# A recommendation tower: four u banks, one mixed bank, squares turned in place, and unused products in the first steps

**Trace summary.** One profiled execution on the slowest core, in us unless ns is written; L12 is line 12 of the kernel. 1 busy time (PEld: TensorE's weight loads), 2 busy tenths in 40 slices (PEclk: granted clock), 3 DMA queues, 4 the chain that ended last, 5 costly groups with the idle time before them and its releaser, 6 DMA issues.

```text
span 194.1 us, 5540 instructions
## 1 busy us (share of the span) xinstructions
PE 154.2 (79%) x2144; PEld 119.9 (62%) x2144; DVE 126.1 (65%) x294; ACT 100.6 (52%) x416; POOL 102.0 (53%) x108
## 2 busy tenths in 40 slices
PE   0265898998776788995999899866989991598994
PEld 0253787445556677554799767665978651494873
DVE  2632965598897885488877877877897688700300
ACT  3013455466776555367854766857557752303152
POOL 1777777777777777777777777878200000000000
PEclk9995555899996555799669999969999999579999
DMA  4533617411111111111011101111000000000000
GB/s 96 165 88 57 269 30 279 148 31 32 27 30 27 29 23 30 27 32 27 25 25 30 32 21 30 26 25 29 19 3 0 3 0 3 0 0 0 3 0 0
DMA packets 5302, 8.37 MB, mean 43 GB/s; under 512 B 2400, under 2 KB 3100, under 8 KB 5021
## 3 DMA queue, kind: packets, MB, share of 16 engines
q0 software_dynamic: 3328, 3.41, 8.0%
q1 hardware_dynamic: 1949, 4.61, 7.3%
HBM read 8.01 MB, written 0.00 MB: 41 GB/s over the span
## 4 chain that ended last, share of the span: by engine, by line
PE 44%; DVE 20%; issue 13%; ACT 11%; POOL 8%; DMA 3%; SPq 0%; DVEq 0%; ACTq 0%
POOL emb L295 8%; PE ps_y L383 7%; PE ps_p L429 6%; PE ps_u L371 6%; DVE y_var L814 5%; PE ps_z L397 5%; DVE rows L824 4%; PE ps_p L411 4%; ACT u_sq L578 3%; DVE y L807 3%; PE ps_p L440 3%; PE ps_u L360 3%; PE ps_y L411 2%; ACT y_sq L592 2%; DVE y_rstd L818 2%
## 5 line engine op out<-in xcount | busy, mean ns | idle before, releaser
L295 POOL DMA_INDIRECT emb<-tbl,idx x104 | 101.8, 979 | 35.1 <-issue 30.8
L383 PE MATMUL ps_y<-wsi,u_norm 64*128 64x96 f32 (+3 forms) x512 | 39.5, 304 | 0.0
L383 PEld LDWEIGHTS ps_y<-wsi,u_norm 64*128 64x128 f32 x512 | 38.8, 228 | 0.8 <-DVE u_norm L799 0.8
L807 DVE SCALAR_TENSOR_TENSOR y<-ps_y,vec,shift 128x512 f32<-128x512 f32 x32 | 23.9, 747 | 13.3 <-PE ps_y L383 13.1
L578 ACT ACTIVATE u_sq<-ps_u 128x128 f32<-128x128 f32 x104 | 27.8, 291 | 0.1
L572 ACT COPY emb_t<-ps_u 128x256 f32<-128x256 f32 (+1 forms) x32 | 10.7, 333 | 33.0 <-PE ps_u L371 23.2
L360 PE MATMUL ps_u<-identity,emb 128*128 128x128 f32 x52 | 13.8, 334 | 15.6 <-issue 12.0
L592 ACT ACTIVATE y_sq<-y 128x512 f32<-128x512 f32 x32 | 20.0, 624 | 11.6 <-DVE y L807 11.5
L397 PE MATMUL ps_z<-rows 128*32 128x33 f32 x1024 | 16.7, 213 | 11.0 <-DVE rows L824 11.0
L371 PE MATMUL ps_u<-ws_c,emb_t 64*128 64x128 f32 x208 | 24.3, 351 | 0.0
L814 DVE TENSOR_REDUCE y_var<-y_sq 128x16 f32<-128x512 f32 x32 | 21.7, 679 | 2.4 <-ACT y_sq L592 2.4
(11 more groups left out here) (105 smaller groups left out, 168.4 us busy)
## 6 DMA issues: line engine op xcount, KB each, us to landing
emb<-tbl,idx POOLq DMA_INDIRECT x104, 2.4
wl<-wl_chunks SPq DMA_DIRECT2D x1, 1280.0 KB
w_top<-w SPq DMA_DIRECT2D x1, 1280.0 KB, 6.2
dense<-dense_t SPq DMA_DIRECT2D x1, 512.0 KB, 4.4
w_top<-w SPq DMA_DIRECT2D x1, 512.0 KB, 3.6
pick<-picks SPq DMA_DIRECT2D x1, 255.0 KB, 2.6
wsi_raw<-wsi_rows SPq DMA_DIRECT2D x1, 208.0 KB, 2.5
wd<-wd_t SPq DMA_DIRECT2D x1, 128.0 KB, 2.5
```

What stands on the lines that cost most here:

```text
L295: pool.indirect_dma_start(emb[:, k, :], None, tbl, bass.IndirectOffsetOnAxis(ap=idx[:, g:g + 1], axis=0),).then_inc(gathered[q], 16)
L383: mm = nc.tensor.matmul(ps_y[:, g % 2, w, lo:hi], u_norm[rows_of, tile, :], wsi[rows_of, tt, b0:b1, :], start=(n == 0), stop=(n == len(par ...
L807: nc.vector.scalar_tensor_tensor(y[:, g % 2, :, :].rearrange("e (w b) p -> e w (b p)", w=2), y_bank(g), col("gs"), shift[:, :, :].rearrang ...
```

**Starting point.**

| what | value |
|---|---|
| median of the runs | 195.98 us |
| the profiled execution, its span | 195.89 us, 194.1 us |
| busy share PE, DVE, ACT, POOL | 79%, 65%, 52%, 53% |
| mean granted TensorE clock | 0.851 |
| clock in 15 to 33 us, 60 to 80 us, 165 to 170 us | 0.50 to 0.53, 0.50, 0.54 |
| one y shift, square, sum, scale (L807, L592, L814, L824) | 747, 624, 679, 692 ns |
| one copy of gathers (L572), mean | 333 ns |

**Reference program.**

```python
x = layer_norm(dense_t @ Wd.T, gd, bd)
y = layer_norm(jnp.einsum('bnd,ed->bne', sparse_t, Ws), gs, bs)
y = jnp.einsum('bne,pn->bep', y, Wsi)
y = jnp.swapaxes(layer_norm(y, gsi, bsi), 1, 2)
T = jnp.concatenate([x[:, None, :], y], axis=1)
Z = jnp.einsum('bnd,bmd->bnm', T, T)
z = layer_norm(Z[:, TRIL_I, TRIL_J] @ Wl.T, gl, bl)      # the first 384 of 512 are used
h = jnp.concatenate([z, r_dense_t], axis=1)
h = jnp.maximum(h @ W_top1 + b_top1, 0.0)
h = jnp.maximum(h @ W_top2 + b_top2, 0.0)
out = h @ W_top3
```

**Modification.** The lag between turning a group and mixing it falls from two steps to one, and the pair products follow one step later. For that there are four banks for u (two sets used in turn, with the turned tiles in one half), and one pair of banks for the mixed y in place of two. The turn of z on VectorE is done in four parts and writes the ten 8 x 8 squares in their final layout, so the copies of the packing are gone. The stages behind a round move between a turn and a projection on TensorE, and use the bank `ps_p`. Those of the last round are cut into parts: each chunk is passed on when it is ready, and VectorE shares the scale and relu work with ScalarE. In steps 0 to 7, one or two 512-column products, whose output nobody reads, stand ahead of the next turn.

```diff
-MIX = 2
-PAIR = MIX + 1
+MIX = 1
+PAIR = 2
+WARM = {0: 2, 1: 2, 2: 1, 3: 1, 4: 1, 5: 1, 6: 1, 7: 1}
+Z_ORDER = 3, 2, "sums", 1, 0
+Z_READY = 5, 5, 4, 4, 3
+TURN_Z = {GROUPS + 1: Z_ORDER[:3], GROUPS + 2: Z_ORDER[3:]}
+TURN_PAIRS = {GROUPS + 2: (4,), GROUPS + 3: (0, 1, 2, 3)}
+LATE_TURNS = (4,), (2, 3), (0, 1)
+LAYER = {GROUPS + 4: (4, 2), GROUPS + 5: (3, 0, 1)}
+STATS = GROUPS + 5
 TURN_L = STATS + 1
 TOP1 = {TURN_L + 1: (0, 1), TURN_L + 2: (2, 3)}
+RELU1 = TURN_L + 2
+TOP2 = RELU1 + 1
...
-        ps_u = ps("ps_u", [128, 2, GT, E])
-        ps_y = ps("ps_y", [128, 2, 2, 512])
+        ps_u = ps("ps_u", [128, 2, 2, GT, E])
+        ps_y = ps("ps_y", [128, 2, 512])
...
             def project(g):
                 pe.wait_ge(emb_copied, g + 1)
-                wait(pe, u_scaled, g)
...
             def mix_features(g):
                 pe.wait_ge(u_scaled, g + 1)
-                wait(pe, y_shifted, g - 1)
+                wait(pe, y_shifted, g)
...
+            def keep_warm(g, n):
+                wait(pe, u_scaled, g - 1)
+                for _ in range(n):
+                    nc.tensor.matmul(ps_u[:, g % 2, 1, :, :].rearrange("p k e -> p (k e)"), identity[:, :], dense[:, 0, :],
+                                     start=True, stop=True)
+
+            def step(s):                      # TensorE
+                turn_gathers(s)
+                other_stages(s)
+                project(s)
+                if live(s - MIX):
+                    mix_features(s - MIX)
+                if live(s - PAIR):
+                    pairs(s - PAIR)
...
+            for s in range(STEPS - 1):
                 step(s)
+                keep_warm(s + 1, WARM.get(s, 0))
+            s = STEPS - 1
+            turn_gathers(s)
+            mix_features(s - 1)
+            project(s)
+            pairs(s - 2)
+            other_stages(s)
+            mix_features(s)
+            pairs(s - 1)
+            other_stages(s + 1)
+            late_top1_dense((0, 1))
+            pairs(s)
+            other_stages(s + 2)
+            for n, chunks in enumerate(LATE_TURNS[:2]):
+                turn_pairs(LAST, chunks, late_turn_bank(n))
+            pe.wait_ge(zt_copied, len(TURN_PAIRS) * LAST + 1)
+            interaction_layer(LAST, LATE_TURNS[0], ps_y[:, 1, :])
             pe.wait_ge(h2_ready, LAST)
+            turn_pairs(LAST, LATE_TURNS[2], late_turn_bank(2))
+            for n, chunks in enumerate(LATE_TURNS[1:]):
+                pe.wait_ge(zt_copied, len(TURN_PAIRS) * LAST + n + 2)
+                interaction_layer(LAST, chunks, ps_y[:, 1, :])
+            late_top1_dense((2, 3))
             output(0, BT * LAST)
+            pe.wait_ge(out_copied, 1)
+            late_turn_layer()
+            late_top1()
+            late_top2()
...
             def step(s):                      # ScalarE
                 if live(s):
                     copy_gathers(s)
...
-                if live(s - 1):
-                    square_u(s - 1)
-                    root_u(s - 1)
+                if live(s):
+                    square_u(s)
+                    root_u(s)
+                if due(s, RELU1) and live(s):
+                    relu1(round_at(s, RELU1))
+                if live(s - MIX):
+                    square_y(s - MIX)
...
                 if live(s - MIX):
                     root_y(s - MIX)
...
+            def turn_z(r, part):              # VectorE
...
+                if part == "sums":
+                    nc.vector.transpose(z_of_sums(), z_raw[:, :, 0])
+                    at = 64 * SQUARES.index((2, 2)) + 24
+                    nc.vector.tensor_copy(z[:, at:at + 2], x_sum[:, r, :]).then_inc(z_ready, 1)
                 else:
+                    nc.vector.transpose(z_rows(part), z_raw[:, :, 1 + 8 * part:9 + 8 * part].rearrange(
+                        "p b j -> p j b")).then_inc(z_ready, 1)
...
             def step(s):
+                if live(s - MIX):
+                    shift_y(s - MIX)
+                if live(s):
+                    invert_u(s)
+                    scale_u(s)
+                if live(s - MIX):
+                    sum_y(s - MIX)
                 if due(s, STATS):
                     stats_l(round_at(s, STATS), ps_p[:, :])
+                for r, parts in due_of(s, TURN_Z):
+                    for part in parts:
+                        turn_z(r, part)
                 if live(s - MIX):
+                    invert_y(s - MIX)
+                    scale_y(s - MIX)
```

More of the change, by code:

```diff
@@ L38 @@
 TOPK = (USED + DD) // 128
-MIX = 2
-PAIR = MIX + 1
+MIX = 1
+PAIR = 2
 STEPS = ROUNDS * GROUPS
[L44 to L47, removed]
+LAST = ROUNDS - 1
+WARM = {0: 2, 1: 2, 2: 1, 3: 1, 4: 1, 5: 1, 6: 1, 7: 1}
+SQUARES = [(jb, ib) for jb in range(P // 8) for ib in range(jb, P // 8)]
+Z_AT = [SQUARES.index((jb, jb)) - jb for jb in range(P // 8)]
+Z_ORDER = 3, 2, "sums", 1, 0
+Z_PARTS = len(Z_ORDER)
+Z_READY = 5, 5, 4, 4, 3
[3 more added lines that the diff above has]
+LAYER = {GROUPS + 4: (4, 2), GROUPS + 5: (3, 0, 1)}
+FIRST, FINAL = LATE_TURNS[0][0], LATE_TURNS[-1][-1]
+STATS = GROUPS + 5
 TURN_L = STATS + 1
 TOP1 = {TURN_L + 1: (0, 1), TURN_L + 2: (2, 3)}
[L50 to L53, removed]
+RELU1 = TURN_L + 2
+TOP2 = RELU1 + 1
 def group_tiles(q):
@@ L195, in dlrm_tower @@
             sem(n) for n in ("y_mm", "y_shifted", "y_squared", "y_summed", "y_root", "y_inv", "y_scaled"))
-        x_placed, z_mm, z_copied, sx_copied, z_ready, z_squared, z_packed = (
-            sem(n) for n in ("x_placed", "z_mm", "z_copied", "sx_copied", "z_ready", "z_squared", "z_packed"))
+        x_placed, z_mm, z_copied, z_ready = (sem(n) for n in ("x_placed", "z_mm", "z_copied", "z_ready"))
         z_turned, zt_copied, l_mm, l_stat, l_aggr, l_root, l_inv, l_scaled, l_turned, lt_ready = (
@@ L200, in dlrm_tower @@
                              "l_turned", "lt_ready"))
-        late_h1_mm, late_h1_ready, late_h2_mm, late_h2_ready = (
-            sem(n) for n in ("late_h1_mm", "late_h1_ready", "late_h2_mm", "late_h2_ready"))
         h1_mm, h1_ready, h2_mm, h2_ready, out_mm, out_copied, stored = (
             sem(n) for n in ("h1_mm", "h1_ready", "h2_mm", "h2_ready", "out_mm", "out_copied", "stored"))
+        lt_part = [sem(f"lt_part{c}") for c in range(USED // 128)]
+        late_h1_mm, late_h2_mm = sem("late_h1_mm"), sem("late_h2_mm")
+        h1_part = [sem(f"h1_part{c}") for c in range(H1 // 128)]
+        h2_part = [sem(f"h2_part{c}") for c in range(H2 // 128)]
         def wait(eng, s, n):
@@ L370, in project @@
                         rows_of = slice(D * half, D * (half + 1))
-                        mm = nc.tensor.matmul(ps_u[:, half, i, :], emb_t[rows_of, g % 2, i, :], ws_c[rows_of, :],
+                        mm = nc.tensor.matmul(ps_u[:, g % 2, half, i, :], emb_t[rows_of, g % 2, i, :], ws_c[rows_of, :],
                                               start=True, stop=True)
@@ L401, in turn_pairs @@
             def turn_pairs(r, chunks, bank):
-                pe.wait_ge(z_packed, len(Z_PACKS) * r + z_pack_of(chunks[-1]) + 1)
+                pe.wait_ge(z_ready, Z_PARTS * r + max(Z_READY[c] for c in chunks))
                 for i, c in enumerate(chunks):
-                    mm = nc.tensor.transpose(bank[:, BT * i:BT * (i + 1)], z_pack[:, 128 * c:128 * (c + 1)], identity[:, :])
+                    mm = nc.tensor.transpose(bank[:, BT * i:BT * (i + 1)], z[:, 128 * c:128 * (c + 1)], identity[:, :])
                 mm.then_inc(z_turned, 1)
@@ L408, in interaction_layer @@
                 for c in chunks:
-                    if c == 0:
+                    if c == FIRST:
                         pe.wait_ge(wl_scaled, CHUNKS)
-                    mm = nc.tensor.matmul(bank, z_t[:, c, :], wl[:, c, :], start=(c == 0), stop=(c == CHUNKS - 1))
-                if chunks[-1] == CHUNKS - 1:
+                    mm = nc.tensor.matmul(bank, z_t[:, c, :], wl[:, c, :], start=(c == FIRST), stop=(c == FINAL))
+                if chunks[-1] == FINAL:
                     mm.then_inc(l_mm, 1)
@@ L419, in turn_layer, with late_turn_layer @@
                 mm.then_inc(l_turned, 1)
+            def late_turn_layer():
+                for c in range(USED // 128):
+                    pe.wait_ge(l_scaled, LAST + c + 1)
+                    nc.tensor.transpose(late_bank(c), l_norm[:, 128 * c:128 * (c + 1)], identity[:, :]).then_inc(l_turned, 1)
             def top1(r, chunks):
@@ L442, in top2, with late_top1_dense @@
                 mm.then_inc(h2_mm, 1)
-            def late_top1(ks, chunks=range(H1 // 128)):
-                if ks[0] == DENSE_K[0]:
-                    pe.wait_ge(u_scaled, STEPS)
+            def late_top1_dense(chunks):
+                pe.wait_ge(u_scaled, STEPS)
+                if chunks[-1] > 1:
                     pe.wait_ge(y_shifted, STEPS)
-                    pe.wait_ge(z_copied, len(Z_COPIES) * (ROUNDS if chunks[-1] == 3 else 0))
-                else:
-                    pe.wait_ge(lt_ready, ROUNDS)
```

(114 more changed lines are left out.)

136 lines of the change are left out of this document (48 added, 88 removed).

**Forecast.** It took a chain closing once per step to bound the loop: 29.6 + 27 x 4.75 = 158 us to step 31's turn, plus 27 us after it, 185, near 186 us of device time, shaded to 185 us, range 176 to 194.

**After the run.** The edit cost 15.9% of the run time.

The kernel takes 228.24 us (median of four runs, 225.92 to 230.31); before, in the same session, it took 196.52 us. The ratio is 1.159, 95% interval 1.146 to 1.171: slower, by about 32 us.

What follows compares the result with a forecast made beforehand.

Steps and rivals of the forecast that it cites:

- 158 us until the last group is turned: Loop: 29.6 + 27 x 4.75 = 158 us for the turn of step 31, 10 us later than before.
- steps of 4.75 us: Loop of 32 steps: 4.6 us on average for the chain closing once per step, raised to 4.75 by ScalarE's round work.
- 27 us behind that: End: 10 us to the last pair products, 7 for the interaction layer, 10 for statistics, three layers and store.
- ring: Loop: project through root of y and copy to the next project, about 4.85 us with four tiles, 4.2 with two.
- The relus and the other ScalarE work of a round add 1 to 2 us per eight steps: 4.75 us: Loop: ScalarE's round work lifts the average step from 4.6 to 4.75 us.
- 8 x 4.6 = 36.8 for the rings as forecast: Loop: 4.6 us is the average step, as three groups of eight have two tiles and take about 4.2 us.
- the 29.6 us that were taken over from before: Start of the loop: step 4's turn, held by its gather, starts at 29.64 us in the kernel before.
- Before, 46 us follow that turn: End of the kernel before: 46 us after step 31's turn, read as 147.81 us, with 6.40 us of low-clock top-layer products.
- the forecast's loss in the loop: Loop: 4.75 us per step against 4.38 before, so the turn of step 31 comes 10 us later.
- its gain at the end: End: 27 us after the turn of step 31 in place of 46, 19 us less.
- The unused products fill idle TensorE time: Loop: the added products whose output nobody reads run in TensorE's idle time.
- The way named for a slower kernel: Loop: one mixed bank and low clock, about 6 us steps; 204 us if half of 27; slower had chance 0.08.

**Why the prediction was wrong.**

It forecast 185 us and a faster kernel: 158 us until the last group is turned, with steps of 4.75 us, and 27 us behind that. The kernel took 228.2 us, 1.159 times the time before.

**Main cause.** In the changed kernel the stages behind a round (the turns of the pairs, the interaction layer, the turn of its output, the top layers) stand on TensorE between the turn of a group and its projection, and what they read is made by VectorE or ScalarE late in the step before. TensorE takes its products in order, so a projection whose input is ready waits behind a stage whose input is not, and with it the squares, the scale, the mix, y and the next copy. In one step the projection's input was there at 140.80 us, a stage in front of it waited until 142.40, and the projection started at 143.23 us; that step took 7.52 us, in each of the three rounds. The Trainium skill says in "TensorE: Matmul & The Clock Gate", section "Step-by-step: what each phase is for", that matmuls stay in program order and only weight loads are pulled ahead; the trace agrees, the projection starting when the stage ended and 2.4 us after its input. Over the loop TensorE waited 30.7 us in front of such stages; the loop became 42.8 us longer.

Three runs, each the changed kernel with an edit, show it. With the same stages in the same place, but one step later, so that their inputs are there, and ScalarE's part of them ahead of the squares, the kernel took 201.8 us (1.026 of before, 1.017 to 1.035): some 26 of the 32 us. With the next group's copy also moved ahead of the root of y, and ScalarE's part of the stages behind it, it took 194.8 us (0.994, 0.978 to 1.009), and nothing of the loss was left. With the stages put back behind the pair products, where they stood before the change, it took 211.5 us (1.078, 1.066 to 1.090). In each of these runs ScalarE's part of the stages moved as well, so TensorE's order alone was not tried in the changed kernel. It was in the kernel before: moving only two stages ahead of the projection took it from 197.7 to 213.0 us (1.074, 1.061 to 1.087), though there they waited only 4.0 us in the loop and their own 14.4 us of products were the larger part of what stood in front.

**Point by point.**

- The prediction took the step to be set by a ring (project, squares, root, scale, sum, root of y, copy, and the next projection) of 4.85 us with four tiles and 4.2 with two. The ring is there, but somewhat shorter: steps whose projection waited for the copy alone took 4.41 and 4.32 us, in the kernel with the stages one step later. The changed kernel's own short steps of 4.74 and 4.26 us show nothing of it: TensorE was busy throughout, and they kept their length when the copy was taken out of the ring. Doing that alone gave nothing (228.9 us); with the stages behind the pair products it gave 10 us (211.5 to 201.5).
- "The relus and the other ScalarE work of a round add 1 to 2 us per eight steps: 4.75 us" is the step that failed: as what a round adds to eight bare rings it counted ScalarE's work, and nothing for TensorE. A round took 49.07 us, against 8 x 4.6 = 36.8 for the rings as forecast: 12 us more, and 6.01 us per step. The stages' own work was taken to hide in TensorE's idle time; that they would have to wait there, and hold the projection up while they did, was not priced. 27 x (6.01 - 4.75) = 34 us of the 43 us between forecast and time; the turn of group 4, from which the sum starts, 3.4 us later than the 29.6 us that were taken over from before, and the end, 5.1 us longer than forecast, make up the rest but for about 1 us.
- "Before, 46 us follow that turn" misread a row. The turn at 147.81 us is that of group 30; group 31's starts at 152.01 us, and 42 us follow. The 4.38 us per step of before came from the same row, divided by 27 steps where it spans 26, which makes 4.5 us. So the forecast's loss in the loop was 6 us and not 10, and its gain at the end 15 and not 19; its sum of 158 + 27 us does not use the row. After, 32 us follow where 27 were forecast. The end did win, by 10 us turn to end.
- "The unused products fill idle TensorE time" is not borne out: 6.1 us of the chain of waits run through them. Without them the kernel took 230.2 us, no gain; they also hold the granted clock at 1.00 in place of 0.80 in the first eight steps. The ninth projection starts at 54.44 us with them and at 53.75 us without.
- The way named for a slower kernel was 6 us steps at the low clock, with the one mixed bank in the way. Steps of 6 us came, but the mixes waited for no bank, and the clock is the smaller part: with an unused product in every step the mean clock rose from 0.842 to 0.922 and the time fell only to 222.8 us.

One round is 13.4 us longer than before, 9.2 us of it in TensorE's idle time and 4.1 in longer work. How the idle part divides between the waits of the stages and the root of the layer's norm that stands ahead of the root of y on ScalarE (it starts at 140.05 us, 0.9 us after the sum of y was done) was not measured apart.

**What to carry to other kernels.**

When work is moved into an engine's idle time, look up when its inputs are ready, not only how long it takes: on an engine that takes its work in order, a stage placed in front of critical work must have its inputs before that place is reached, or be put one step later. A longer lag is no cure by itself: in the kernel before, with its lag of two steps, two stages moved ahead of the projection still cost 15 us. And check by the count of instructions which group a row belongs to before a span is measured from it.

**What the runs showed that was not expected.**

The same work in front of a projection was dear in one kernel and nearly free in another. In the kernel before, two stages moved ahead of the projection cost 15 us, about as much as their products take in the loop (14.4 us). In the changed kernel with the stages one step later, the top layers in the same place take 10.9 us in the loop, and the whole kernel loses about 5. TensorE waits 28.5 us for copies there; that the work lies in this time is likely, but no run shows it by itself.

In the stretch read here the low clock follows a wait. In the changed kernel the step from 111.67 us had TensorE busy for 2.55 of 5.82 us, and the next ran at a clock of 0.50 (1.2 of 2.4 GHz). At the low clock a mix took 1.62 us and a projection 1.16, at 1.00 they took 0.84 and 0.65. But a high clock was worth little for its own sake: in the kernel with stages one step later and the copy ahead, products in all steps raised the mean from 0.919 to 0.983 and the time rose from 194.8 to 199.6 us.
